# An attention and quantised feed-forward kernel: second layer norm's sums moved to ScalarE, attention products over 128 rows, x rows turned before the warm-up, new orders

## The diff under test

- The sums of the second layer norm are made in `attn_out` on ScalarE: the copy of the attention result out of PSUM also accumulates its sum, a one-column instruction turns that into minus the mean, and a second pass over the 128x512 PSUM bank squares the difference and accumulates. VectorE's `bn_stats` and `bn_aggr` of the second layer norm are gone.
- `vals` and `probsT` have 128 partitions instead of 77; GpSimd zeroes them at the start, and the attention product contracts over 128 rows.
- TensorE transposes tile 0 of x ahead of the 24 warm-up products, and SyncE's list begins with the rows of x; `load_rows(2)` comes ahead of `load_weights(3)`.
- The lists of all engines are in a new order from the beginning to the end; the full new orders of ScalarE, TensorE and VectorE are left out below but for their beginnings. A table load for GELU that stood in the middle of ScalarE's list now stands at its end, and one for Exp near its beginning.

```diff
@@ -156,10 +156,11 @@
         nmax = sb("nmax", [P, ALL_TILES], F32)
         ssum = sb("ssum", [P, ALL_TILES], F32)
         rsum = sb("rsum", [P, ALL_TILES], F32)
-        probsT = [sb(f"probsT{g}", [S2, TILES * P], F32) for g in range(GROUPS)]
+        probsT = [sb(f"probsT{g}", [P, TILES * P], F32) for g in range(GROUPS)]
         x1 = [sb(f"x1_{g}", [P, TILES, E], F32) for g in range(GROUPS)]
-        bn2 = sb("bn2", [P, ALL_TILES, 6], F32)
-        mv2 = sb("mv2", [P, ALL_TILES, 2], F32)
+        sum2 = sb("sum2", [P, ALL_TILES], F32)
+        minus_mean2 = sb("minus_mean2", [P, ALL_TILES], F32)
+        squares2 = sb("squares2", [P, ALL_TILES], F32)
         var2 = sb("var2", [P, ALL_TILES], F32)
         rstd2 = sb("rstd2", [P, ALL_TILES], F32)
         shift2 = sb("shift2", [P, ALL_TILES], F32)
...
                     sp.wait_ge(s, 16 * (ALL_TILES // 2))
 
+            load_rows(0)
             load_part(0)
+            load_part(1)
+            load("ctx")
+            load("columns")
             load("wk")
-            load_rows(0)
-            load("columns")
-            load("ctx")
-            load_mask(0)
-            for n in range(1, 4):
-                load_part(n)
+            load_part(2)
+            load_part(3)
             load("wq")
             load_weights(1)
             load_rows(1)
+            load("wv")
             load_weights(2)
-            load("wv")
+            load_mask(0)
             load("wo")
-            load_weights(3)
             load("bo")
             load_rows(2)
+            load_weights(3)
+            load("bias")
+            load_rows(3)
             load_mask(1)
-            load_rows(3)
...
+                for zeroed in (vals, *probsT):
+                    nc.gpsimd.memset(zeroed[:, :], 0.0).then_inc(unused_zeroed, 1)
...
-                nc.scalar.activation(x1[g][:, t, :], av_banks[t % 2][:, :], ACT.Copy).then_inc(av_out, 1)
+                bank = av_banks[t % 2]
+                nc.scalar.activation(x1[g][:, t, :], bank[:, :], ACT.Copy, accum_out=sum2[:, T:T + 1])\
+                    .then_inc(ln2_summed, 1)
+                act.wait_ge(ln2_summed, T + 1)
+                nc.scalar.activation(minus_mean2[:, T:T + 1], sum2[:, T:T + 1], ACT.Copy, scale=-1.0 / E)\
+                    .then_inc(ln2_mean_ready, 1)
+                act.wait_ge(ln2_mean_ready, T + 1)
+                nc.scalar.activation(bank[:, :], bank[:, :], ACT.Square, bias=minus_mean2[:, T:T + 1],
+                                     accum_out=squares2[:, T:T + 1]).then_inc(av_out, 1)
 
             def proj_seed(T):
 
@@ -626,121 +641,122 @@
                     act.wait_ge(const_ready, 1)
                 nc.scalar.activation(table[:, :], consts[:, 0:1], function)
...
+            job_away("xT0", 0)
             job_away("k", 0)
             job_away("k", 1)
-            job_away("xT0", 0)
+            set_table(ACT.Exp)
             job_away("k", 2)
             job_away("k", 3)
             job_away("xT0", 1)
...
@@ -779,6 +795,7 @@
                 elif kind == "v" and n == 0:
                     pe.wait_ge(wv_loaded, 16)
                 elif kind in ("xT0", "xT1") and n % 2 == 0:
+                    pe.wait_ge(ident_ready, 1)
                     pe.wait_ge(x_loaded[(int(kind[-1]) * TILES + n) // 2], 16)
 
                 if j >= JOB_BANKS:
@@ -949,117 +966,115 @@
                 if HC // KC in quarters:
                     mm.then_inc(proj_done, 1)
...
 
+            job("xT0", 0)
             warm(24)
-            job("k", 0)
-            job("k", 1)
-            job("xT0", 0)
-            job("k", 2)
-            job("k", 3)
+            for n in range(0, 4):
+                job("k", n)
             job("xT0", 1)
...
 
-            def ln2_bn(T):
-                g, t = tile_of(T)
-                dve.wait_ge(av_out, T + 1)
-                nc.vector.bn_stats(bn2[:, T, :], x1[g][:, t, :]).then_inc(ln2_stats, 1)
-
-            def ln2_aggr(n):
-                dve.wait_ge(ln2_stats, 2 * n + 2)
-                for T in (2 * n, 2 * n + 1):
-                    nc.vector.bn_aggr(mv2[:, T, :], bn2[:, T, :]).then_inc(ln2_mv, 1)
+            def ln2_spread(n):
+
                 r = slice(2 * n, 2 * n + 2)
-                dve.wait_ge(ln2_mv, 2 * n + 2)
-                nc.vector.tensor_scalar(var2[:, r], mv2[:, r, 1], LN_EPS, None, ALU.add).then_inc(ln2_var, 1)
+                dve.wait_ge(av_out, 2 * n + 2)
+                nc.vector.tensor_scalar(var2[:, r], squares2[:, r], 1.0 / E, LN_EPS, ALU.mult, ALU.add)\
+                    .then_inc(ln2_var, 1)
 
             def ln2_shift(n):
                 r = slice(2 * n, 2 * n + 2)
                 dve.wait_ge(ln2_rstd, n + 1)
-                nc.vector.scalar_tensor_tensor(out=shift2[:, r], in0=mv2[:, r, 0], scalar=-1.0, in1=rstd2[:, r],
-                                               op0=ALU.mult, op1=ALU.mult).then_inc(ln2_ready, 1)
+                nc.vector.tensor_tensor(shift2[:, r], minus_mean2[:, r], rstd2[:, r], ALU.mult).then_inc(ln2_ready, 1)
 
             def prepare():
 
...
@@ -1246,13 +1254,14 @@
                 dve.wait_ge(ident_ready, 1)
                 nc.vector.tensor_copy(identb[:, :], ident[:, :]).then_inc(const_ready, 1)
 
+            prepare()
             part_max(0)
-            prepare()
-            for n in range(1, 4):
-                part_max(n)
+            part_max(1)
             ln1_bn(0, 0)
+            ln1_bn(0, 1)
+            part_max(2)
+            part_max(3)
             quant_out("wfc", 0)
-            ln1_bn(0, 1)
             quant_max("wfc", 1)
             centre_keys()
```

More of the change, by code:

```diff
@@ L77 @@
 JOBS = [
-    ("k", 0), ("k", 1), ("xT0", 0), ("k", 2), ("k", 3), ("xT0", 1), ("keys", 0), ("key_mean", 0), ("xT0", 2),
-    ("xT0", 3), ("key_bias", 0), ("v", 0), ("v", 1), ("v", 2), ("v", 3), ("xT1", 0), ("xT1", 1), ("xT1", 2),
-    ("xT1", 3),
+    ("xT0", 0), ("k", 0), ("k", 1), ("k", 2), ("k", 3), ("xT0", 1), ("keys", 0), ("key_mean", 0),
+    ("key_bias", 0), ("xT0", 2), ("xT0", 3), ("v", 0), ("v", 1), ("v", 2), ("v", 3), ("xT1", 0), ("xT1", 1),
+    ("xT1", 2), ("xT1", 3),
 ]
@@ L217, in xattn_ffn @@
         av_primed, av_seeded = [sem(f"av_primed{i}") for i in range(2)], sem("av_seeded")
-        ln2_stats, ln2_mv, ln2_var, ln2_rstd, ln2_ready = (
-            sem(n) for n in ("ln2_stats", "ln2_mv", "ln2_var", "ln2_rstd", "ln2_ready"))
+        ln2_summed, ln2_mean_ready, ln2_var, ln2_rstd, ln2_ready = (
+            sem(n) for n in ("ln2_summed", "ln2_mean_ready", "ln2_var", "ln2_rstd", "ln2_ready"))
         xn_done = sem("xn_done")
@@ L332, in _ @@
             load_weights(6)
-            load("bias")
             flip_weights(0)
@@ L342, in _ @@
             store(0)
+            store(1)
             for n in range(3, 6):
                 flip(n)
-            store(1)
+            store(2)
             flip(6)
-            for n in range(2, 8):
+            for n in range(3, 8):
                 store(n)
@@ L457, in _ @@
             mask_bias(1)
+            rest_of_bias(0)
+            rstd_2(1)
+            rstd_1(1)
             w_scale("wp", 0)
-            rstd_1(1)
-            rstd_2(1)
             probs_scale(2)
-            rest_of_bias(0)
+            probs_scale(3)
             rest_of_bias(1)
@@ L469, in _ @@
             w_scale("wp", 3)
-            for n in range(1, 4):
-                h_scales(n)
+            h_scales(1)
             rstd_2(3)
-            for n in range(4, 7):
+            for n in range(2, 7):
                 h_scales(n)
@@ L635, in _ @@
             job_away("keys", 0)
+            job_away("key_bias", 0)
             job_away("xT0", 2)
+            job_away("xT0", 3)
             turn_away("wfc", 0, 0)
-            job_away("xT0", 3)
+            job_away("v", 0)
+            job_away("v", 1)
             turn_away("wfc", 0, 1)
-            job_away("key_bias", 0)
-            job_away("v", 0)
+            job_away("v", 2)
+            job_away("v", 3)
             attn_seed(0, 0)
-            for n in range(1, 4):
-                job_away("v", n)
+            turn_away("wfc", 1, 0)
             exps(0)
-            turn_away("wfc", 1, 0)
             turn_away("wfc", 1, 1)
+            exps(1)
             values_out()
-            turn_away("wfc", 2, 0)
+            job_away("xT1", 0)
             probs_out(0)
-            job_away("xT1", 0)
+            job_away("xT1", 1)
+            cut_bias(0)
             attn_seed(0, 1)
-            job_away("xT1", 1)
-            exps(1)
             attn_out(0, 0)
-            set_table(ACT.Exp)
             attn_out(0, 1)
-            turn_away("wfc", 2, 1)
             attn_seed(0, 2)
@@ L661, in _ @@
             job_away("xT1", 2)
+            job_away("xT1", 3)
             attn_seed(0, 3)
             attn_out(0, 2)
-            job_away("xT1", 3)
             attn_out(0, 3)
             normalize(0)
+            turn_away("wfc", 2, 0)
+            turn_away("wfc", 2, 1)
```

(174 more changed lines are left out.)

30 lines of the change are left out of this document (12 added, 18 removed).

## The computation

```python
def _layernorm(x, axis=-1, eps=1e-05):
    m = jnp.mean(x, axis=axis, keepdims=True)
    v = jnp.var(x, axis=axis, keepdims=True)
    return (x - m) / jnp.sqrt(v + eps)

def xattn(query, key_value, attention_mask, Wq, bq, Wk, bk, Wv, bv, Wo, bo):
    q = jnp.einsum('bqe,fe->bqf', query, Wq) + bq
    k = jnp.einsum('bke,fe->bkf', key_value, Wk) + bk
    v = jnp.einsum('bke,fe->bkf', key_value, Wv) + bv
    attn = jnp.einsum('bqe,bke->bqk', q, k) / jnp.sqrt(512)
    attn = jax.nn.softmax(jnp.where(attention_mask == 0, -jnp.inf, attn), axis=-1)
    out = jnp.einsum('bqk,bke->bqe', attn, v)
    return jnp.einsum('bqe,fe->bqf', out, Wo) + bo

def block_quant(v, m_bits, bk):            # blocks of 32 along the last dim, m_bits = 3
    vb = v.reshape(*lead, K // bk, bk)
    amax = jnp.max(jnp.abs(vb), axis=-1, keepdims=True)
    e = jnp.floor(jnp.log2(jnp.maximum(amax, tiny)))
    scale = jnp.exp2(e - m_bits)
    return (jnp.round(vb / scale) * scale).reshape(v.shape)

def lowprec_linear(x, w, b, m_bits, bk):
    return jnp.einsum('bsk,nk->bsn', block_quant(x, m_bits, bk), block_quant(w, m_bits, bk)) + b

def ffn(x, w_fc, b_fc, w_proj, b_proj):    # 512 -> 2048 -> 512
    h = jax.nn.gelu(lowprec_linear(x, w_fc, b_fc, 3, 32), approximate=False)
    return lowprec_linear(h, w_proj, b_proj, 3, 32)

# x (4, 2048, 512), context (4, 77, 512), mask (4, 2048, 77), all f32 / int32
x = x + xattn(_layernorm(x), context, mask, Wq, bq, Wk, bk, Wv, bv, Wo, bo)
x = x + ffn(_layernorm(x), w_fc, b_fc, w_proj, b_proj)
```

## The kernel as it stood

| | before |
|---|---|
| time, median of 2 runs (slowest core) | 154.0 us (153.5 to 154.5) |
| profiled execution: its own time | 152.07 us |
| profiled execution: span of the slowest core (core 2) | 150.4 us |
| spans of cores 0 to 7, us | 150.0, 143.2, 150.4, 140.4, 140.2, 143.7, 139.4, 150.2 |
| granted TensorE clock of cores 0 to 7 | 0.920, 0.986, 0.921, 0.988, 0.986, 0.985, 0.987, 0.943 |
| busy on core 2: PE / VectorE / ScalarE / GpSimd | 126.5 / 111.0 / 84.6 / 41.1 us |
| chain that ended last, shares by engine | PE 40%, VectorE 25%, ScalarE 13%, DMA 9% |
| TENSOR_REDUCE, SCALAR_TENSOR_TENSOR of 128x2048 on VectorE | 2.3 us each |

### Profiler output for the unedited kernel

One profiled execution on the slowest core, in us unless ns is written; L12 is line 12 of the kernel. 1 busy time (PEld: TensorE's weight loads), 2 busy tenths in 40 slices (PEclk: granted clock), 3 DMA queues, 4 the chain that ended last, 5 costly groups with the idle time before them and its releaser, 6 DMA issues.

```text
span 150.4 us, 1865 instructions; the slowest of 8 cores (139.4 to 150.4 us)
## 1 busy us (share of the span) xinstructions
PE 126.5 (84%) x670; PEld 75.5 (50%) x677; DVE 111.0 (74%) x129; ACT 84.6 (56%) x134; POOL 41.1 (27%) x63
## 2 busy tenths in 40 slices
PE   0896999999989889546488796989999999979990
PEld 0236999999944549322233342344443444435440
DVE  0103865199899599999999997999979997995000
ACT  0003420162093999599976989755988549604621
POOL 7003202005232159106560182026040171200000
PEclk9998555559999999999959999999999999999999
DMA  4989999989969920008820777250776307979211
GB/s 133 251 173 337 241 380 326 320 241 400 318 163 343 327 90 0 0 2 78 271 76 1 139 140 136 46 110 0 148 145 154 67 0 148 82 198 280 90 70 70
DMA packets 31376, 24.42 MB, mean 162 GB/s; under 512 B 24708, under 2 KB 25092, under 8 KB 30728
## 3 DMA queue, kind: packets, MB, share of 16 engines
q1 hardware_dynamic: 31368, 24.31, 61.5%
HBM read 16.22 MB, written 2.10 MB: 122 GB/s over the span
## 4 chain that ended last, share of the span: by engine, by line
PE 40%; DVE 25%; ACT 13%; DMA 9%; issue 4%; POOL 2%; SPq 2%; another core or an unknown queue 1%; POOLq 0%; DVEq 0%
PE fc_ps L808 8%; DVE h_top L1133 7%; DVE h_val L1140 6%; DMA bv_col<-in_bv 6%; DVE q_raw L1114 5%; PE attn_ps L831 5%; PE fc_ps L900 5%; PE fc_ps L796 4%; DMA hqT<-h_val 4%; PE attn_ps L947 3%; PE proj_ps L947 3%; DVE q_val L1127 3%; PE turn_ps L761 3%; ACT hid L615 3%; PE fc_ps L792 3%
## 5 line engine op out<-in xcount | busy, mean ns | idle before, releaser
L900 PE MATMUL fc_ps<-wfcT,xqT 128*128 128x512 bf16 x124 | 30.7, 394 | 7.3 <-ACT fc_ps L603 4.7
L900 PEld LDWEIGHTS fc_ps<-wfcT,xqT 128*128 128x128 bf16 x128 | 12.2, 100 | 24.7 <-issue 10.4
L1114 DVE SCALAR_TENSOR_TENSOR q_raw<-w_in,q_mid 128x2048 bf16<-128x2048 f32 x8 | 18.4, 2300 | 0.7 <-POOL q_mid L361 0.7
L615 ACT ACTIVATE hid<-fc_ps 128x1024 f32<-128x1024 f32 x16 | 16.3, 1018 | 3.7 <-PE fc_ps L900 3.6
L1140 DVE SCALAR_TENSOR_TENSOR h_val<-hid,h_val 128x2048 bf16<-128x2048 f32 x7 | 16.0, 2285 | 1.3 <-POOL h_val L374 1.3
L1089 DVE TENSOR_REDUCE q_top<-w_in 128x64 f32<-128x2048 f32 x7 | 16.0, 2280 | 1.2 <-DMA w_in<-in_w_fc 1.2
L603 ACT ACTIVATE fc_ps<-bfc 128x1024 f32<-128x1024 f32 x16 | 16.3, 1022 | 0.2
L947 PE MATMUL attn_ps<-wpT,hqT 128*128 128x512 bf16 x64 | 15.1, 379 | 1.0 <-DMA hqT<-h_val 0.9
L1133 DVE TENSOR_REDUCE h_top<-hid 128x64 f32<-128x2048 f32 x7 | 15.8, 2277 | 0.0
L947 PE MATMUL proj_ps<-wpT,hqT 128*128 128x512 bf16 x64 | 15.3, 379 | 0.0
L372 POOL TENSOR_SCALAR h_pow<-h_top 128x64 f32<-128x64 int16 x7 | 6.9, 980 | 27.5 <-DVE h_top L1133 23.9
(11 more groups left out here) (107 smaller groups left out, 214.6 us busy)
## 6 DMA issues: line engine op xcount, KB each, us to landing
w_in<-in_w_proj SPq DMA_DIRECT2D x4, 1024.0 KB, 6.7
w_in<-in_w_fc SPq DMA_DIRECT2D x3, 1024.0 KB, 15.3
xin<-in_x SPq DMA_DIRECT2D x4, 512.0 KB, 15.3
out<-x SPq DMA_DIRECT2D x8, 256.0 KB, 3.2
w_in<-in_w_fc SPq DMA_DIRECT2D x4, 256.0 KB, 7.9
hid<-in_WkT SPq DMA_DIRECT2D x1, 1024.0 KB, 6.9
x<-in_WqN SPq DMA_DIRECT2D x1, 1024.0 KB, 9.7
x<-in_WvT SPq DMA_DIRECT2D x1, 1024.0 KB, 18.3
```

Source lines behind the costliest of these rows:

```text
L615: nc.scalar.activation(hid[T % HID_RING][:, u * HALF:(u + 1) * HALF], fc_ps[u][:, :], ACT.Gelu, scale=UNSCALE).then_inc(staged, 1)
L900: mm = nc.tensor.matmul(fc_ps[u][:, j * E:(j + 1) * E], xqT[:, T, c, :], wfcT[:, c, cols], start=False, stop=(c == KC - 1), skip_group_che ...
L1114: nc.vector.scalar_tensor_tensor(out=q_raw[:, 0:blocks * BLK].rearrange("p (b j) -> p b j", j=BLK), in0=src, scalar=SHRINK, in1=mid[:, :, ...
```

## Measured

The kernel now needs 4.3% less time.

| | before | after |
|---|---|---|
| time, median of all executions | 153.36 us (150.84 to 155.47, 10) | 145.4 us (143.98 to 154.16, 11) |
| profiled execution: its own time | 152.07 us | 146.99 us |
| profiled execution: span of the slowest core | 150.4 us (core 2) | 145.2 us (core 3) |
| busy on the slowest core: PE / VectorE / ScalarE / GpSimd | 126.5 / 111.0 / 84.6 / 41.1 us | 120.9 / 107.3 / 93.0 / 43.7 us |
| chain that ended last | PE 40%, VectorE 25%, ScalarE 13%, DMA 9% | PE 47%, ScalarE 24%, DMA 10%, VectorE 5% |

The ratio is 0.957, with a 95% interval of 0.950 to 0.964; it leaves some executions out as disturbed, so it is a little nearer to 1 than the ratio of the two medians, 0.948. The kernel became faster, and the prediction (143 us, 138 to 151) holds the time.

A forecast was written before the change was run, and what follows sets the result against it. TensorE's clock on the slowest cores and, after about 40 us, VectorE were taken to bind. Slowest core 150 to 143 us, with VectorE's 4 us about 139, plus 3 us gives 142 (149 if one core falls); forecast 143.0, range 138 to 151.

The forecast's parts named there:

- The gap behind the warm-up closes, and the slowest core goes from 150 to 143 us: TensorE's early stage: x turned first moves the warm-up over the key-weight wait; if the clock holds everywhere, 150 becomes 143 us.
- It may start the keys 1 us later: Start of TensorE's key products: moving the warm-up later, to about 14 us, may delay them by 1 us.
- VectorE's 6.3 us, less 2 us eaten by ScalarE, bring 4 us: After about 40 us: bn_stats (5.3 us) and aggregates (about 1 us) leave VectorE; ScalarE's added 9.4 us eats 2.
- Contracting over 128 rows changes no duration that I can see: Attention products on TensorE: contracting over 128 rows was forecast to change no visible duration.
- 3 us between the span of the slowest core and the time of the kernel: Whole kernel: 3 us between span and time, giving 142 us if the clock holds, 149 if one core falls.

## Afterwards

### Why the time was predicted rightly, and which steps failed

The main cause of the gain is TensorE's clock in the first quarter of the kernel. Before, TensorE ran out of warm-up products at about 11 us and idled 1.4 to 1.5 us for the last of the small loads (bias columns) on cores 0 and 2, and then ran at granted clock 0.50 (the 1.2 GHz level) until about 35 us; core 7 fell at 21 us, after a second wait of 1.64 us. These three took 150 us where the others took 139 to 144. With one tile of x transposed ahead of the warm-up, and nothing else of the change, the kernel took 145.24 us instead of 153.1, with all eight cores at 142.1 to 143.5 us; with the changed kernel's warm-up put back in front it took 153.83 us, with six cores at 0.50 again. That is the 8 us of the measured gain (153.36 to 145.4), both ways.

The forecast of 143 us held by this part, and in the rest by luck. It was put near the sum for a clock that holds: 143 us for the slowest core, less 4 us for VectorE, plus 3 us around the span, 142 us. The 4 us did not come, and the 3 us are 1.7 to 1.9, so that two errors of opposite sign left 3 us between 142 and 145.4. The clock alone, 143 + 1.75 us, gives 144.8.

The Trainium skill, page "TensorE: Matmul & The Clock Gate", section "HAM oscillation — how this bites in real kernels", describes a product kernel whose waits for data between bursts of products bring the clock back to the slow level, so that the next products start slow. The traces agree in kind: a wait of 1.49 us for a load was followed by a fall to 0.50 on core 2. The wait alone does not decide it: before the change core 5 waited 1.57 us at the same place and held 1.00.

Point by point:

- *The gap behind the warm-up closes, and the slowest core goes from 150 to 143 us.* Right. The warm-up now ends at 13.2 to 14.6 us, the gap ahead of the key products is 0 to 0.99 us on all eight cores, and none fell before 40 us in the profiled execution. One of eleven executions (154.16 us, cores at 151.4 and 152.4 us with clock 0.90) was still long.
- *It may start the keys 1 us later.* Right, and left out of the sum. In the mean of the eight cores the key products start at 13.95 instead of 12.97 us. VectorE's first rounding starts at 15.45 to 19.35 us where it started at 14.73 to 18.93, so in the mean it is no later (16.8 against 16.6 us).
- *VectorE's 6.3 us, less 2 us eaten by ScalarE, bring 4 us.* This is the term that failed: against the kernel before it brought nothing net. The turn alone gives the same 145 us as the entire change, and the cores that held their clock early took 141.4 us in the mean before (five cores) and 142.5 us after (eight). Core 4 went from 140.2 to 142.4 us; VectorE's last rounding there ends at 128.47 instead of 127.98 us. ScalarE was 9.94 of 10, 14.78 of 15 and 23.74 of 25 us busy between 50 and 100 us (7.93, 14.29 and 18.80 before), and VectorE waited for it instead; in the chain that ended last TensorE holds the rest to itself from 85 us on. Between 38 and 130 us VectorE waits 3.1 to 5.0 us per core for ScalarE in the changed kernel, 4.1 in the mean, and not at all when the sums are put back on VectorE in the new orders. Of 6.3 us that leaves 2.2, and this is what was measured: 144.2 us in the mean of the cores with the sums on VectorE, 142.1 with them on ScalarE. (The mean clock was 0.978 in the one and 0.988 in the other, so a part of the 2 us can be the clock's.)

  The new orders cost nearly as much again: with the sums on VectorE the cores took 142.6 us in the old orders with the turn (three executions of 145.2 us), and 144.2 us with everything else as changed. With the sums moved in the old orders, on top of the early turn, VectorE waited 12.6 to 15.2 us for ScalarE and the kernel took 157.08 us, 10 to 12 us more than without. So the new orders are what makes the moved sums bearable, and the two together come out at about zero. The error was to take 6.3 us off the busiest engine and charge only for how full the next one was. The longer `attn_out`, 1.86 us instead of 0.6, also sits in a chain in which TensorE waits for it before it turns the next probabilities and VectorE waits for it before it can go on.
- *Contracting over 128 rows changes no duration that I can see.* True of durations (0.59 us for a product either way) and wrong in what followed: with 77 rows put back the kernel took 150.68 us, 5.3 us more, because the 1.71 us in which TensorE waits for ScalarE's second pass at 44 us is then followed by clock 0.50 until past 60 us on six of eight cores. With 128 rows four cores stayed up and four fell for some 3 us only. Another part of the change makes this gap: with the sums put back on VectorE the wait at this place is 0.25 us, and the longest of TensorE between 40 and 50 us is 0.47. So one part of the change makes a gap and another shields the clock from it, and the prediction saw neither. Without the shield 150.68 us would still have been inside the range of 138 to 151, but at its edge.
- *3 us between the span of the slowest core and the time of the kernel.* Mis-sized: the time is 1.7 to 1.9 us above the slowest span in every execution of every kernel here (152.07 against 150.4 us before, 145.4 against 143.6 us in the median execution after). A distance of 3 us and more comes out only if the median of 154.0 us is set against the span of another, shorter execution.

The Trainium skill, page "TensorE: Matmul & The Clock Gate", section "Why this matters for your kernels", says that a single product with few rows of contraction takes as long as one with 128. The runs agree: 0.59 us at 77 and at 128 rows.

What stays open: what exactly TensorE must have done ahead of a gap for its clock to survive it; which part of the new orders costs the 1.6 us; and why the cores at full clock lose about 1 us by the turn alone (142.6 us in the mean against 141.4). No run separates these.

### What to carry to other kernels

Compare the granted clock core by core before counting busy times: three of eight cores in the slow clock set this kernel's time, and moving one transposition ahead of the warm-up, so that filler products cover the wait for the weights and not the wait before it, was worth 8 us, where 6 us of work taken off the busiest engine brought nothing net. When work moves to another engine, price the chain it lengthens and the gaps that it makes in TensorE's list, not only how full the receiver is. A part of a change that alters no duration, such as padding the contraction, can still be worth 5 us through the clock, so take it out on its own before you call it neutral. What lies between span and time is read from one and the same execution, never from a median and a span of another.

### What the runs showed of the hardware that was not expected

The number of rows over which the f32 attention products contract changed what the clock did around one and the same gap of 1.71 us: with 77 rows all eight cores fell to 0.50 (1.2 GHz) and six stayed there past 60 us, with 128 rows four did not fall and four came back after some 3 us. Without the slowest execution of either, 22 of 40 cores had a mean clock below 0.95 with 77 rows, and none of 88 with 128. And gaps of nearly one length behind the warm-up ended either way: 1.33, 1.45 and 1.57 us without a fall, 1.40, 1.49 and 1.77 us with one. So did the gaps ahead of the products with the query weights, a few us later: 1.46, 1.53 and 1.73 us without, 1.64 us with a fall. Once fallen in the early stage, the clock stayed at 0.50 for 13 to 20 us, and for over 35 us on one core of another run, although TensorE was busy without a pause.
